# A recommendation tower: a first pass in another order, and the Gram in four parts between quarters of the first layer

**Trace summary.** The page is one execution under the profiler, slowest core; times in us unless marked ns, Lnnn a source line. Parts: engine busy times, 40 slices in busy tenths (PEclk is TensorE's granted clock), DMA queues, the critical chain, the costliest instruction groups (busy, mean ns, idle before and its releaser), DMA issues.

```text
span 391.7 us, 15176 instructions
## 1 busy us (share of the span) xinstructions
PE 348.4 (89%) x6472; PEld 331.4 (85%) x6472; DVE 243.9 (62%) x306; ACT 148.2 (38%) x303; POOL 250.8 (64%) x265
## 2 busy tenths in 40 slices
PE   0476747699999999999999999999999999999995
PEld 0476746699979999999989998999989998999995
DVE  0994983189365793659367766479367846678133
ACT  2354631253335242443236243524235234534321
POOL 6887717777777777577766776577766776670000
PEclk9975978599999999999999999999999999999999
DMA  6995583234333223333323332343323342120000
GB/s 175 253 256 152 134 284 91 57 77 97 92 90 81 78 80 82 83 85 95 88 81 75 80 102 69 71 101 80 79 83 75 80 108 55 47 54 7 0 2 1
DMA packets 20606, 36.04 MB, mean 92 GB/s; under 512 B 7698, under 2 KB 9490, under 8 KB 20596
## 3 DMA queue, kind: packets, MB, share of 16 engines
q1 hardware_dynamic: 12260, 18.84, 18.0%
q0 software_dynamic: 8192, 16.79, 17.3%
q10 hardware_dynamic: 144, 0.26, 0.2%
HBM read 35.87 MB, written 0.01 MB: 92 GB/s over the span
## 4 chain that ended last, share of the span: by engine, by line
PE 81%; POOL 9%; issue 5%; DMA 2%; DVE 1%; ACT 0%; POOLq 0%
PE oh_ps L641 38%; PE work_ps L667 13%; PE work_ps L715 10%; POOL emb L296 9%; PE tr_ps L652 7%; PE work_ps L750 5%; PE work_ps L679 3%; DMA emb<-table,ids_sb 2%; PE work_ps L696 1%; PE work_ps L688 1%; PE oh_ps L750 1%; PE work_ps L692 1%; PE oh_ps L738 1%; DMA ids_sb<-ids 0%; PE tr_ps L738 0%
## 5 line engine op out<-in xcount | busy, mean ns | idle before, releaser
L296 POOL DMA_INDIRECT emb<-table,ids_sb x256 | 249.9, 976 | 101.2 <-issue 70.5
L506 DVE TENSOR_TENSOR onehot<-ids_b,rows_ps 125x1024 fp32r<-125x1024 int32 (+1 forms) x160 | 190.7, 1239 | 31.4 <-PE oh_ps L641 30.4
L641 PE MATMUL oh_ps<-onehot,hi 125*128 125x256 f32 x656 | 174.9, 302 | 17.4 <-DVE onehot L506 14.1
L641 PE MATMUL oh_ps<-onehot,lo 125*128 125x256 f32 x656 | 167.4, 290 | 0.0
L641 PEld LDWEIGHTS oh_ps<-onehot,hi 125*128 125x128 f32 x656 | 130.2, 199 | 23.4 <-DVE onehot L506 18.0
L641 PEld LDWEIGHTS oh_ps<-onehot,lo 125*128 125x128 f32 x656 | 130.7, 199 | 0.0
L360 ACT ACTIVATE emb_t<-oh_ps 128x256 f32<-128x256 f32 x80 | 51.3, 641 | 108.9 <-PE oh_ps L641 107.2
L667 PE MATMUL work_ps<-emb_t 128*32 128x26 f32 x4096 | 52.1, 196 | 9.5 <-issue 5.4
L667 PEld LDWEIGHTS work_ps<-emb_t 128*32 128x32 f32 x4096 | 45.0, 111 | 16.9 <-issue 12.8
L652 PE MATMUL tr_ps<-ident,emb 128*128 128x128 f32 x256 | 35.7, 282 | 12.1 <-DMA emb<-table,ids_sb 12.1
L376 ACT ACTIVATE emb_t<-tr_ps 128x512 f32<-128x512 f32 x64 | 43.4, 744 | 7.1 <-PE tr_ps L652 7.1
(11 more groups left out here) (77 smaller groups left out, 230.3 us busy)
## 6 DMA issues: line engine op xcount, KB each, us to landing
ids_b<-ids_t SPq DMA_DIRECT2D x39, 256.0 KB, 3.4
emb<-table,ids_sb POOLq DMA_INDIRECT x256
emb_t<-table SPq DMA_DIRECT2D x3, 448.0 KB
dense_sb<-dense_t SPq DMA_DIRECT2D x8, 128.0 KB
emb<-table SPq DMA_DIRECT2D x2, 448.0 KB
gram<-table SPq DMA_DIRECT2D x2, 448.0 KB
pairs<-table SPq DMA_DIRECT2D x2, 448.0 KB
gram<-w SPq DMA_DIRECT2D x1, 768.0 KB, 4.6
```

The costliest lines, as they stand in the source:

```text
L296: pool.indirect_dma_start(emb[:, i, s, :], None, tables[t], bass.IndirectOffsetOnAxis(ap=ids_sb[:, i, t:t + 1], axis=0),).then_inc(gathere ...
L506: dve.tensor_tensor(onehot[:, n % ONEHOT_BUFFERS, 0:h, :], ids_b[0:CHUNK_ROWS, u, :].unsqueeze(1).to_broadcast([CHUNK_ROWS, h, PAIR]), row ...
L641: mm = pe.matmul(oh_ps[u % 2][:, 0, :], part[:, CHUNK_BASE[u] + chunk, :], onehot[:, (HALVES * u + s) % ONEHOT_BUFFERS, c, :], start=chunk ...
```

**Starting point.**

- time, median of 3: 391.77 us
- the profiled execution: its time / its span: 393.46 / 391.7 us
- TensorE products busy: 348.4 us, 89% of the span
- VectorE busy: 243.9 us, 62%
- ScalarE busy: 148.2 us, 38%
- GpSimd busy: 250.8 us, 64%
- share of TensorE in the chain that ended last: 81%

**Computes.**

```python
e = jnp.stack([tbl_0[ids[:, 0]], ..., tbl_25[ids[:, 25]]], axis=1)        # 2048 x 26 x 128
combined = jnp.concatenate([dense_output[:, None, :], e], axis=1)         # 2048 x 27 x 128
interactions = jnp.einsum('bfd,bgd->bfg', combined, combined)
iu, ju = jnp.triu_indices(27, k=1)
z = jnp.concatenate([dense_output, interactions[:, iu, ju]], axis=1)
h = jnp.concatenate([z, r_dense_output], axis=1)                          # 2048 x 607
h = jnp.maximum(h @ W_top1 + b_top1, 0.0)                                 # 512
h = jnp.maximum(h @ W_top2 + b_top2, 0.0)                                 # 256
y = h @ W_top3                                                            # 1
```

**Modification.** Four places:

- The tables are lent `emb_t` first (three of them) and `emb` second (two); the gathers of the second tile wait for five low parts, not two. TensorE starts after two low parts.
- VectorE makes the four one-hot halves of the first two units ahead of all low parts; from the third table on, each low part is directly ahead of its own one-hot halves.
- The loads of the dense rows and of the first layer's dense weights come after all tables. The ids of the next pass (`load_ids`, and the first of five `spread_ids`) are loaded at the end of the pass before, in the first pass ahead of the last table.
- The Gram uses one bank. The first layer is made in four quarters, one of the four blocks of rows for all outputs each, and a quarter goes ahead of each part of the Gram, after the last unit. The rectifications follow, on ScalarE between the moves of the Gram's parts, on VectorE after the one-hot halves of the next pass's first two units.

```diff
-GRAM_BANK = [[2, 0], [2, 1]]
+GRAM_BANK = 2
...
-        homes = [emb ... for k in range(IN_EMB)]
-        homes += [emb_t ... for k in range(IN_EMB_T)]
+        homes = [emb_t ... for k in range(IN_EMB_T)]
+        homes += [emb ... for k in range(IN_EMB)]
...
+                if u + 1 == ONE:
+                    for g in range(NG):
+                        sp.wait_ge(gathered[0][g], 16 * GROUP)
+                    load_ids(2, 0)
                 load_table(u)
...
-                if u + 1 == OWN_HOMES + 2:
-                    load_dense(0)
-                    sp.dma_start(w1_dense, ...)
-                    sp.dma_start(w1_twice[:, :], ...)
+            load_dense(0)
+            sp.dma_start(w1_dense, ...)
+            sp.dma_start(w1_twice[:, :], ...)
...
+            sp.wait_ge(onehot_ready, 2 * HALVES)
+            spread_ids(1, 0)
             sp.wait_ge(lo_made, ONE)
             sp.dma_start(w1_raw, ...)
             sp.dma_start(w2_raw, ...)
...
                 if g == 0:
-                    pool.wait_ge(lo_made, IN_EMB)
+                    pool.wait_ge(lo_made, OWN_HOMES)
...
-            for u in range(OWN_HOMES + 1):
+            for u in range(IN_EMB_T + 1):
                 table_hi(u)
-            act.wait_ge(lo_made, OWN_HOMES)
+            act.wait_ge(lo_made, IN_EMB_T)
...
-                relu_hi(b - 1, 0)
                 take_onehot(b, 9)
-                relu_hi(b - 1, 1)
+                take_gram(b, 0, 0)
+                take_gram(b, 0, 1)
+                take_gram(b, 1, 0)
+                for f in range(2):
+                    relu_hi(b - 1, f)
+                take_gram(b, 1, 1)
                 dense_hi(b)
...
-            for u in range(2):
-                table_lo(u)
-                first_onehot(u)
-            table_lo(2)
-            for u in range(2, ONE):
-                if u + 1 < ONE:
-                    table_lo(u + 1)
+            make_table(0, 0)
+            make_table(0, 1)
+            table_lo(0)
+            table_lo(1)
+            for u in range(2, ONE):
+                table_lo(u)
                 first_onehot(u)
...
-                relu_lo(b - 1, 0)
                 with dve.If(b < LAST):
                     make_table(b + 1, 0)
-                relu_lo(b - 1, 1)
+                    make_table(b + 1, 1)
+                for f in range(2):
+                    relu_lo(b - 1, f)
                 dense_lo(b)
-                with dve.If(b < LAST):
-                    make_table(b + 1, 1)
...
-                if (i, u) == (0, 1):
-                    pe.wait_ge(h1_lo_made, b * 2 + (2 * AHEAD - 1))
-                if (i, u) == (1, 0):
-                    pe.wait_ge(gram_moved, b * 4 + 1)
-                if (i, u) == (1, 1):
-                    pe.wait_ge(h1_lo_made, b * 2 + 2 * AHEAD)
+                else:
+                    pe.wait_ge(gram_moved, b * 4 + (2 * i + u))
...
+            pe.wait_ge(lo_made, 2)
             with pe.Fori(0, STEPS) as b:
...
-                with pe.If(b > 0):
-                    first(b - 1, 0)
                 unit(b, 9)
-                with pe.If(b > 0):
-                    first(b - 1, 1)
-                for i in range(2):
-                    for u in range(2):
-                        gram_products(b, i, u)
+                for q, k in enumerate((3, 0, 1, 2)):
+                    with pe.If(b > 0):
+                        first(b - 1, k)
+                    gram_products(b, q // 2, q % 2)
```

More of the change, by code:

```diff
@@ L146, in build @@
         whole = CHUNKS[0] * D
-        homes = [emb[:, 1, :, :].rearrange("p s d -> p (s d)")[:, k * whole:(k + 1) * whole] for k in range(IN_EMB)]
-        homes += [emb_t[:, :, :, :].rearrange("p t s f -> p (t s f)")[:, k * whole:(k + 1) * whole] for k in range(IN_EMB_T)]
+        homes = [emb_t[:, :, :, :].rearrange("p t s f -> p (t s f)")[:, k * whole:(k + 1) * whole] for k in range(IN_EMB_T)]
+        homes += [emb[:, 1, :, :].rearrange("p s d -> p (s d)")[:, k * whole:(k + 1) * whole] for k in range(IN_EMB)]
         homes += [(gram_row, pairs_row)[k % 2] for k in range(ONE - OWN_HOMES)]
@@ L249, in _ @@
                     spread_ids(0, (u + 1) // 2)
-                if u + 1 == OWN_HOMES + 2:
-                    load_dense(0)
-                    sp.dma_start(w1_dense, w1[0:D, :]).then_inc(w1_dense_ready, 16)
-                    sp.dma_start(w1_twice[:, :], w1[D + 3 * P:D + 3 * P + D, :]).then_inc(w1_dense_ready, 16)
+            load_dense(0)
+            sp.dma_start(w1_dense, w1[0:D, :]).then_inc(w1_dense_ready, 16)
+            sp.dma_start(w1_twice[:, :], w1[D + 3 * P:D + 3 * P + D, :]).then_inc(w1_dense_ready, 16)
             sp.dma_start(b2_sb[:, :], b2.rearrange("(a n) -> a n", a=1).to_broadcast([P, H2])).then_inc(vectors_ready, 16)
@@ L260, in _, with next_loads @@
             sp.dma_start(w2_raw, w2.rearrange("(k p) n -> p k n", p=P)).then_inc(w2_ready, 16)
[L262 to L269, removed]
+            def next_loads(b):
+                for k in range(1, ONE // 2):
                     sp.wait_ge(onehot_ready, b * UNIT_HALVES + ((2 * k + 2) * HALVES - UNIT_HALVES))
@@ L277, in _ @@
                 load_dense(b)
+            with sp.Fori(1, LAST) as b:
+                next_loads(b)
+                sp.wait_ge(onehot_ready, b * UNIT_HALVES + 2 * HALVES)
+                spread_ids(b + 1, 0)
+                for g in range(NG):
+                    sp.wait_ge(gathered[0][g], b * (16 * GROUP) + 16 * GROUP)
+                load_ids(b * 2 + 2, 0)
+            next_loads(LAST)
             sp.wait_ge(y_made, STEPS + 1)
@@ L381, in take_gram @@
                 act.activation(gram[:, :, i, u * HALF_QUADS:(u + 1) * HALF_QUADS],
-                               work_ps[GRAM_BANK[i][u]].rearrange("r (q g) -> r g q", g=SPAN)[:, 0:SIDE, :], ACT.Copy)\
+                               work_ps[GRAM_BANK].rearrange("r (q g) -> r g q", g=SPAN)[:, 0:SIDE, :], ACT.Copy)\
                    .then_inc(gram_moved, 1)
@@ L411, in _ @@
             take_slots(0, 0, 1)
+            table_hi(4)
             take_onehot(0, 1)
+            table_hi(5)
+            take_onehot(0, 2)
             table_hi(6)
-            take_onehot(0, 2)
             take_slots(0, 0, 2)
             take_slots(0, 0, 3)
+            take_onehot(0, 3)
             table_hi(7)
-            take_onehot(0, 3)
             act.wait_ge(consts_made, len(row_i) + 2)
@@ L421, in _ @@
                            ACT.Copy).then_inc(pads_made, 1)
+            take_onehot(0, 4)
             table_hi(8)
-            take_onehot(0, 4)
             take_onehot(0, 5)
@@ L426, in _ @@
             take_onehot(0, 6)
+            take_onehot(0, 7)
             put_dense(0)
             dense_hi(0)
-            take_onehot(0, 7)
             take_slots(0, 1, 0)
             take_slots(0, 1, 1)
-            act.wait_ge(w1_ready, 16)
-            act.activation(w1_sb[0][:, 0:3, :], w1_raw, ACT.Copy).then_inc(w_hi_made, 1)
             take_onehot(0, 8)
@@ L436, in _ @@
             take_slots(0, 1, 3)
+            act.wait_ge(w1_ready, 16)
+            act.activation(w1_sb[0][:, 0:3, :], w1_raw, ACT.Copy).then_inc(w_hi_made, 1)
             take_onehot(0, 9)
@@ L471, in _ @@
                 take_slots(b, 1, 3)
-                relu_hi(b - 1, 0)
                 take_onehot(b, 9)
-                relu_hi(b - 1, 1)
+                take_gram(b, 0, 0)
[4 more added lines that the diff above has]
+                take_gram(b, 1, 1)
                 dense_hi(b)
-                for i in range(2):
-                    for u in range(2):
-                        take_gram(b, i, u)
             for n in TURNS_ACT:
@@ L666, in gram_products @@
                         sample = (u * HALF_QUADS + q) * SHARE + j
-                        mm = pe.matmul(work_ps[GRAM_BANK[i][u]][j * SPAN:(j + 1) * SPAN, q * SPAN:q * SPAN + SIDE],
+                        mm = pe.matmul(work_ps[GRAM_BANK][j * SPAN:(j + 1) * SPAN, q * SPAN:q * SPAN + SIDE],
                                        emb_t[:, i, sample, :], emb_t[:, i, sample, 1:SLOTS], start=True, stop=True)
@@ L673, in turn @@
                     pe.wait_ge(gram_moved, b * 4 + 4)
+                    pe.wait_ge(h1_lo_made, b * 2 + 2 * AHEAD)
                 if n >= WORK:
@@ L702, in h1_out, with first @@
                 return bank[:, (n % 2) * PAIR:(n % 2 + 1) * PAIR]
[L704 to L708, removed]
+            def first(b, k):
+                if k == 3:
                     pe.wait_ge(dense_lo_made, b + 1)
                     pe.wait_ge(h2_biased, b + 1)
-                for k, n in order:
-                    if f == 0 and n == 0 and k in (0, 1):
-                        pe.wait_ge(pairs_lo_made, b * 2 + (k + 1 + AHEAD))
+                    pe.wait_ge(pairs_lo_made, b * 2 + (2 + AHEAD))
+                for n in range(N1):
                     for w, x in SPLIT_PRODUCTS:
@@ L716, in first @@
                                        dense_in[:, x, :] if k == 3 else pairs_in[x][:, k, :],
```

(6 more changed lines are left out.)

**Forecast.** The prediction took TensorE to bound the kernel almost from end to end, with all long waits in the first pass. It summed 391.8 + 0 (first pass) + 2.2 (steady loop) = 394.0 us, range 388 to 398.

**Effect.** Slower: a run takes 1.2% more time than it did.

| | before | after |
|---|---|---|
| time, median (10 runs each) | 391.84 us | 397.31 us (394.77 to 398.03) |
| ratio to before | | 1.012, 95% interval 1.0093 to 1.0147 |
| the profiled execution: its time / its span | 393.46 / 391.7 us | 396.85 / 395.1 us |
| first product of the second pass | 75.87 us | 75.25 us |
| a steady pass (third to seventh) | 42.84 to 42.87 us | 43.58 to 43.66 us |

A forecast was written before the change was run, and what follows sets the result against it.

The forecast's parts named there:

- The sum's term for the changes: Steady loop: three more Gram/first-layer pairs in seven passes, 21 at 0.1 to 0.3 us: 2 to 6 us, likeliest 2.2.
- most of the 0.22 us lost behind the Gram was the loop's return: After the Gram: most of the 0.22 us lost should be the loop's return, the reason for choosing 2.2 us.
- That the new order removes no wait in the steady loop: After the first pass TensorE hardly waits, so a new order pays only if its instructions run closer together.
- The first pass at -2 to +2 us, centre 0: First pass: all its changes to orders, loads and bank together change the time by -2 to +2 us, centre 0.
- one-hot halves made early bring TensorE nothing: First pass: halves made ahead of the tables do not start TensorE earlier, as it also waits for two low parts.
- the last gather's transfer sets the end: First pass: GpSimd's last gather goes out at about 48.9 us, its transfer takes 7.82 us, and the rest follows.
- The loads moved behind the tables: First pass: loads of dense rows and weights move nearer to the last gathers, which the bulk weights still meet.
- The one bank: First pass: each Gram part waits for the one before to be moved out, partly inside 5.4 us of issue.
- The strongest way to a faster kernel: Loads out of the first 30 us and quarters between Gram parts bring gathers and Gram instructions some 4 us sooner: 388 us.

**Why the prediction was right in its direction and wrong in its size.**

**Main cause.** The Gram was one run of products of 32 columns; the change cuts it into four with quarters of the first layer, products of 128 columns, between them. Each of the three more changes to and fro in a pass costs TensorE about 0.25 us in a steady pass (the stage from the second tile's transposes to the next pass takes 16.17 us for 15.42, 0.75 us for three) and 0.28 to 0.29 us in the last (13.77 for 12.89). Over passes three to eight that is 4.7 us of the 5.5 us by which the medians differ. In the second pass the changes were paid for by a Gram that ran faster in parts (7.22 us for 8.46). Passes two to eight together are 4.0 us longer; by the medians the other 1.5 us belong to the first pass, judged below. Put on the old first pass, the kernel with this loop alone took 395.84 us, 1.07% (0.66 to 1.49) over the kernel before; with the four quarters in a row and the Gram unbroken, the changed kernel's steady pass was back to 42.9 us, from 43.6.

**The sum's term for the changes** was the step that failed, in its size. The prediction had 0.1 to 0.3 us for one change and took 0.1, 2.2 us in all; it measured 0.25 to 0.29 us, 4.7 us over passes three to eight. The reasoning was that most of the 0.22 us lost behind the Gram was the loop's return, so that little was left for a change. The first half was right: with the gathers of the later passes left out, the last part takes 1.51 us in a pass that ends in the loop's return, and 1.26 in the last pass, which has none. But the change has a cost beside that gap. The first wide product after a Gram part is followed only after 0.22 us, not 0.12; the step into the Gram is 0.21 us, not 0.12; and the rest, about 0.1 us, is in the Gram part itself (4.92 us for 4.63 in the last pass, over three more parts). One of these signs stood in the rows of before: the first product after the Gram was shown with 0.38 us, its followers with 0.28. The Trainium skill, TensorEngine Tiling (Array Packing), section Tiling Modes (Key Properties), says that a change of the tiling mode drains TensorE. The trace agrees on the way in: the first weights of the Gram are loaded only with its first product, 0.32 us after the last wide ones, where wide weights go 0.11 us ahead. The way back isn't explained by that alone: the first wide product behind transposes, which use the whole array, has its follower only after 0.20 us too. No run here separates the array's shape from the number format and the size of the products.

**That the new order removes no wait in the steady loop** was right. In a steady pass TensorE stood idle in the stage of the first layer's last part and the Gram for 15.42 - 14.75 = 0.67 us before and 16.17 - 15.60 = 0.57 after. In the last pass it was busy for 12.89 us of 12.89 before and 13.77 of 13.77 after, so whatever was added came out of its own time.

**"The first pass at -2 to +2 us, centre 0"** was inside its bounds and off in its centre: with the new first pass alone the kernel took 393.92 us, 0.47% (0.17 to 0.78) or 1.8 us more. That one-hot halves made early bring TensorE nothing held (it starts at 13.3 us, not 11.8), as did that the last gather's transfer sets the end (7.32 us of transfer, 7.82 before). What the prediction left out is GpSimd's wait for five low parts, not two: with the first pass changed alone it stood still for 2.2 us ahead of its 17th gather, where it had gone on after 0.3. With the wait for half the tile relaxed to four low parts the pause was gone and the kernel took 392.29 us, 0.19% (-0.03 to 0.41) over before. The two intervals overlap, so that this wait is the cost is likely and not shown. The loads moved behind the tables, which the prediction suspected, kept their new place in that run, so they are not shown to cost anything.

**The one bank** did what was said, that in the first pass each Gram part waits for the one before to be moved out, partly inside idle time that was there already: 2.5 us of such waits came, and 2.4 us of the 5.4 us of issue inside the Gram went away.

**The strongest way to a faster kernel**, the Gram's products arriving sooner with quarters between them, was real in one pass: in the second the Gram fell from 8.46 us to 7.22 (7.18 with the loop alone), and the stage from 16.72 to 15.98 us (16.03). In a steady pass a part takes 1.75 us, a fourth of the 7 us before. With each part and quarter cut in two, eight parts, the Gram fell from 7.3 us to between 6.15 and 6.64 in the steady passes, but 1.34 us were added in the last pass, the profiled execution lost 3.2 us in the first, and the kernel took 398.87 us. Why short runs of products escape much of the slowing is not settled.

The time, 397.31 us, lay inside the range of 388 to 398 us, near its upper end, 3.3 us over the sum of 394.0. The parts measured alone (1.07% and 0.47%) come to more than both together (1.20%, 0.93 to 1.47), which their intervals allow.

**What to carry to other kernels.**

Count the changes between products of the whole array and products of 32 columns on TensorE as work: here one to and fro costs 0.25 to 0.33 us, as much as two or three wide products, and no wait in the profile shows it; the steps into and out of the small products do. Interleaving on a full engine pays only if it takes away a wait or a slow pace that is larger, as it did here in the second pass alone. And when space is lent from one owner to another, look at which engine's wait moved: here GpSimd, which issued its gathers of the first pass almost without a break, was made to wait for three more tables to be split, and stood still for 2 to 4 us.

**What was not expected of the hardware.**

The Gram of before takes 4.63 us in the last pass and 7.13 to 7.20 in the five steady ones, of which the loop's return is about 0.25. GpSimd's gathers make the difference. The timeline of GpSimd, before:

```profile
200.15 0.95 POOL L296 DMA_INDIRECT emb<-table,ids_sb  x1 [0.30 <-issue]
202.85 0.95 POOL L296 DMA_INDIRECT emb<-table,ids_sb  x1 [1.75 <-PE work_ps L667]
```

And the Gram's products in slices of 0.4 us around that pause (window, length, busy time and count of PE and PEld, clock, DMA share, GB/s):

```profile
199.10:199.50 0.40, 0.37 (x20) 0.26 (x20) 1.00 0.67 164
...
199.90:200.30 0.40, 0.37 (x37) 0.27 (x25) 1.00 0.00 0
200.30:200.70 0.40, 0.38 (x19) 0.30 (x19) 1.00 0.47 102
...
201.10:201.50 0.40, 0.40 (x68) 0.40 (x62) 1.00 0.76 218
...
202.30:202.70 0.40, 0.40 (x70) 0.40 (x61) 1.00 0.00 0
```

While gathers go out, 19 to 40 products start in a slice (0.00 to 0.67 of DMA share); in the pause 64 to 70, whether other transfers move 218 GB/s or none. Wide products show nothing of it: their step is 0.12 us in either case. With all gathers of seven passes and the loads of their ids left out of the changed kernel its Gram parts took 1.22 us (1.51 with the loop's return) and the time was 383.43 us, 14 us less. By what way a gather slows small products, no run here shows.

Gathers are slowed in their turn: in the first pass most take 0.94 us, and those that meet one of VectorE's subtractions of a table up to 1.97 us (GpSimd at 16.43 us, VectorE at 16.36 us in the kernel before). The Trainium skill, GPSIMD Engine Reference, section Specifications, says that GpSimd shares its SBUF interfaces with VectorE and meets contention from VectorE instructions with two SBUF inputs, which a subtraction here has. The trace agrees: a gather that meets most of a subtraction takes 0.7 to 1.0 us longer, one that meets only its end 0.3 to 0.5 us.
